# A recommender kernel: gathers by quarters, features made beside the second GRU layer, dense stage begun without the session feature

**Profiler page.** One profiled execution on the slowest core, in us unless ns is written; L12 is line 12 of the kernel. 1 busy time (PEld: TensorE's weight loads), 2 busy tenths in 40 slices (PEclk: granted clock), 3 DMA queues, 4 the chain that ended last, 5 costly groups with the idle time before them and its releaser, 6 DMA issues.

```text
span 1268.0 us, 12936 instructions
## 1 busy us (share of the span) xinstructions
PE 1039.1 (82%) x3590; PEld 483.8 (38%) x3590; DVE 680.1 (54%) x1103; ACT 530.2 (42%) x764; POOL 470.6 (37%) x438
## 2 busy tenths in 40 slices
PE   1476586665759896994859999789979999999997
PEld 0122232222223232232213333223326777777774
DVE  4042332333225574673699999998885444343441
ACT  0063343433335464563336767466773212122122
POOL 6757657777355575443680002950000000000000
PEclk9977788887779898997779999999999999999998
DMA  5979988889898899976112223122230221221210
GB/s 81 103 124 86 117 135 145 102 137 112 100 93 138 202 155 168 181 160 92 63 66 99 100 99 127 71 98 100 99 108 27 71 71 35 70 70 35 70 39 1
DMA packets 49786, 125.33 MB, mean 99 GB/s; under 512 B 13863, under 2 KB 16995, under 8 KB 49769
## 3 DMA queue, kind: packets, MB, share of 16 engines
q0 software_dynamic: 11520, 23.62, 28.4%
q1 hardware_dynamic: 33928, 85.79, 19.6%
q10 hardware_dynamic: 4320, 15.73, 3.1%
HBM read 93.44 MB, written 31.53 MB: 99 GB/s over the span
## 4 chain that ended last, share of the span: by engine, by line
PE 54%; POOL 12%; issue 10%; DMA 10%; DVE 6%; SPq 4%; ACT 2%; DVEq 0%; POOLq 0%; ACTq 0%
PE ps L612 18%; POOL work L388 11%; PE ps L497 10%; PE ps L518 6%; PE ps L501 6%; PE ps L523 5%; DMA work<-in_emb_item,ids_now 5%; DMA work<-session_x_T 4%; PE ps L642 3%; PE ps L618 2%; DVE work L951 1%; DVE XH L1009 1%; DVE work L946 1%; DMA bout<-in_bout 1%; PE ps L489 1%
## 5 line engine op out<-in xcount | busy, mean ns | idle before, releaser
L388 POOL DMA_INDIRECT work<-in_emb_item,ids_now x312 | 307.2, 985 | 122.0 <-issue 102.4
L497 PE MATMUL ps<-work,wx 128*128 128x512 f32 x480 | 263.5, 677 | 34.7 <-DMA work<-session_x_T 16.2
L938 DVE SCALAR_TENSOR_TENSOR work<-ps,bhh,XH 128x512 f32<-128x512 f32 x60 | 45.0, 751 | 222.8 <-ACT XH L711 219.8
L518 PE MATMUL ps<-h,wh 64*128 64x512 f32 x480 | 138.3, 653 | 29.0 <-DVE h L956 29.0
L497 PEld LDWEIGHTS ps<-work,wx 128*128 128x128 f32 x480 | 99.6, 215 | 153.6 <-issue 149.3
L523 PE MATMUL ps<-h,wh 128*128 128x512 f32 x240 | 137.9, 657 | 0.0
L489 PE MATMUL ps<-ident,work 128*128 128x128 f32 x240 | 46.2, 324 | 110.9 <-DMA work<-in_emb_item,ids_now 74.4
L501 PE MATMUL ps<-work,wx 128*64 128x512 f32 x480 | 134.9, 641 | 0.0
L612 PE MATMUL ps<-x_hi,w_lo 128*128 128x512 f32 x330 | 131.4, 398 | 1.7 <-DVE w_lo L1066 1.7
L612 PE MATMUL ps<-x_hi,w_hi 128*128 128x512 f32 x330 | 129.1, 391 | 0.0
L612 PE MATMUL ps<-x_lo,w_hi 128*128 128x512 f32 x330 | 129.1, 391 | 0.0
(11 more groups left out here) (156 smaller groups left out, 1417.7 us busy)
## 6 DMA issues: line engine op xcount, KB each, us to landing
work<-layer_h_T SPq DMA_DIRECT2D x60, 512.0 KB, 3.9
session_x_T<-work ACTq DMA_DIRECT2D x30, 512.0 KB, 5.9
layer_h_T<-h SPq DMA_DIRECT2D x120, 128.0 KB, 6.5
w1r<-in_w SPq DMA_DIRECT2D x16, 960.0 KB, 4.7
work<-session_x_T SPq DMA_DIRECT2D x28, 512.0 KB, 8.1
work<-in_emb_item,ids_now POOLq DMA_INDIRECT x312, 7.8
act_rows<-small_ids SPq DMA_DIRECT2D x60, 64.0 KB, 10.4
w2r<-in_w SPq DMA_DIRECT2D x17, 128.0 KB, 2.1
```

The costliest lines, as they stand in the source:

```text
L388: pool.indirect_dma_start(dst, None, table, bass.IndirectOffsetOnAxis(ap=idx.bitcast(U32), axis=0)).then_inc(done, 16)
L497: nc.tensor.matmul(ps_rz[f][:, c, :], wx[l][:, f, 0:2, :].rearrange("p g n -> p (g n)"), src[:, par, f ^ swap, cols], start=True, stop=Fal ...
L518: last = nc.tensor.matmul(ps_rz[f][:, c, :], wh[l][rows, 0, :], h[rows, old, c, :], start=False, stop=True, skip_group_check=True)
L938: V.scalar_tensor_tensor(t_buf[:, c, :], ps_hn(c, own), bhh[:, l, 2:3], r[l][:, c, :], ALU.add, ALU.mult)\
```

**Timings so far.**

| what | us |
|---|---|
| median of three runs | 1269.4 |
| the profiled execution's own time | 1270.18 |
| its span | 1268.0 |
| PE busy, whole span | 1039.1 (82%) |
| DVE, ACT, POOL busy | 680.1, 530.2, 470.6 |
| chain that ended last, by engine | PE 54%, POOL 12%, issue 10%, DMA 10%, DVE 6% |
| 100 to 400 us (gathers of pairs): PE busy 207.6, POOL busy 197.9, DMA share | 0.84 to 0.90 |
| 450 to 550 us (layer 0 from DRAM): DMA share | 0.93 to 0.95 |
| 700 to 800 us (layer 1): PE, DVE, ACT busy | 97.1, 93.9, 71.1 |
| 800 to 830 us (layer 1, GpSimd normalises): PE, DVE, POOL busy | 21.9, 29.7, 29.3 |
| 24 one-hot feature products (PE L581) | 5.24 |
| 8 passes of the row sums (PE L664) | 3.59 |

**Computes.**

```python
e_item = emb_item[item_id]                       # so too e_last, e_lci, e_city, e_cp, e_price, ...
pooled = max over 10 of emb_item[past_interactions]
sess = concat(emb_item[past_interactions_sess], emb_act[past_actions_sess])   # (1024, 30, 256)
sess = bigru(bigru(sess, layer 0), layer 1)      # r, z, n gates; both directions over 30 steps
pooled_sess = max over the 30 steps of sess
emb_concat = concat(e_item, pooled, e_price, e_city, e_last, e_impidx)
s = sum(emb_concat); sum_sq = s * s; sq_sum = sum(emb_concat * emb_concat)
second = 0.5 * (sum_sq - sq_sum)
concat15 = concat(15 tiles of 128: the embeddings, pooled, pooled_sess, and 4 products
                  e_item*pooled, e_item*e_last, e_item*e_lci, e_impidx*e_lii)
x = batchnorm(concat15)                          # statistics over the batch
h = relu(x @ w1.T + b1)                          # 1920 -> 1852
h = batchnorm(concat(cont, h, sum_sq, sq_sum, second, cont * cont, neighbor_prices))
out = sigmoid(relu(h @ w2.T + b2) @ wout + bout)
```

**Patch.**

1. Each quarter of a pair has its own gather semaphore, and GpSimd refills a quarter when that quarter of two pairs before has been transposed. TensorE takes the quarters 3, 0, 1, 2 between the products of a step.
2. Past columns use four ring slots instead of one, with loops unrolled.
3. The ten features are no longer transposed between the layers. Half of one goes through bank 7 after each of the first 20 items of layer 1, with ScalarE evacuating. Both columns of a step take turns on bank 6 for the candidate product.
4. The first step of layer 1 takes the last h by a copy on ScalarE; its initial state is a zero tile.
5. GpSimd keeps the four product features and the small tables; squares, normalisation and high parts go to ScalarE, low parts and statistics to VectorE, row sums to TensorE, each tied to an item of layer 1.
6. The first dense block takes its ten other features right after layer 1, the session feature last.

The diff, cut to its core:

```diff
-            def gather_pair(j, par, first=False):
-
-                nc.gpsimd.tensor_copy(ids_now[:, par, :], ids_ok[:, bass.ds(j * (2 * BT), 2 * BT)]).then_inc(s_now, 1)
+            def gather_pair(j, par, slot, first=False):
+
+                nc.gpsimd.tensor_copy(ids_now[:, slot, :], ids_ok[:, bass.ds(j * (2 * BT), 2 * BT)]).then_inc(s_now, 1)
                 pool.wait_ge(s_now, j + 1)
                 pool.sem_inc(s_tick_pool, 1)
-                for f in range(2):
-                    for b in range(BT):
-                        gather(ring[:, par, f, b, :], ids_now[:, par, f * BT + b:f * BT + b + 1], d["emb_item"],
-                               s_gath[par])
-
-            gather_pair(0, 0)
-            gather_pair(1, 1)
-            with pool.Fori(1, PAIRS // 2) as i:
-                for u in range(2):
-                    j = i * 2 + u
-                    pool.wait_ge(s_t, (j - 1) * 4)
-                    gather_pair(j, u)
-            pool.wait_ge(s_t, (PAIRS - 2) * 4)
-            gather_pair(PAIRS - 1, 0)
+                for q in range(4):
+                    if not first:
+                        pool.wait_ge(s_t, (j - 2) * 4 + q + 1)
+                        pool.sem_inc(s_tick_pool, 1)
+                    half, f = q // 2, q % 2
+                    for b in range(4 * half, 4 * half + 4):
+                        gather(ring[:, par, f, b, :], ids_now[:, slot, f * BT + b:f * BT + b + 1], d["emb_item"],
+                               s_gath[par][q])
+
+            gather_pair(0, 0, 0, True)
+            gather_pair(1, 1, 1, True)
+            with pool.Fori(0, (PAIRS - 3) // 4) as i:
+                for u in range(4):
+                    gather_pair(i * 4 + 2 + u, u % 2, (u + 2) % 4)
+            gather_pair(PAIRS - 1, 0, 2)
...
             def past_column(k):
-                pool.wait_ge(s_fpool, k)
-                nc.gpsimd.tensor_copy(ids_now[:, 1, 0:BT], ids_ok[:, bass.ds((k + T) * BT, BT)]).then_inc(s_fnow, 1)
-                pool.wait_ge(s_fnow, k)
-                pool.sem_inc(s_tick_pool, 1)
+                if k > 4:
+                    pool.wait_ge(s_fpool, k - 3)
                 for b in range(BT):
-                    gather(ring[:, 0, 0, b, :], ids_now[:, 1, b:b + 1], d["emb_item"], s_fring)
+                    gather(ring[:, k % 4 // 2, k % 2, b, :], col(T + k)[:, b:b + 1], d["emb_item"], s_fring[k % 4])
...
             G = nc.gpsimd
-            steps = [0]
-
-            def link(ins):
-
-                ins.then_inc(s_pw, 1)
-                steps[0] += 1
-                pool.wait_ge(s_pw, steps[0])
-
-            pool.wait_ge(s_fe[0], 5)
-            pool.wait_ge(s_fe[1], 5)
-            for o, a, b in ((X_INTER, X_ITEM, X_POOL), (X_ILAST, X_ITEM, X_LAST), (X_ILC, X_ITEM, X_LCI),
-                            (X_IMPL, X_IMP, X_LII)):
-                last = G.tensor_tensor(XH[:, o, :], XH[:, a, :], XH[:, b, :], ALU.mult)
-            last.then_inc(s_feat, 1)
-
-            x0, x1 = REFERENCE_TILES[0:2]
-            link(G.tensor_tensor(acc[:, 0, :], XH[:, x0, :], XH[:, x1, :], ALU.add))
-            link(G.tensor_tensor(acc[:, 1, :], XH[:, x0, :], XH[:, x0, :], ALU.mult))
-            link(G.tensor_tensor(sq, XH[:, x1, :], XH[:, x1, :], ALU.mult))
-            for x in REFERENCE_TILES[2:6]:
-                link(G.tensor_tensor(acc[:, 1, :], acc[:, 1, :], sq, ALU.add))
-                link(G.tensor_tensor(acc[:, 0, :], acc[:, 0, :], XH[:, x, :], ALU.add))
-                link(G.tensor_tensor(sq, XH[:, x, :], XH[:, x, :], ALU.mult))
-            G.tensor_tensor(acc[:, 1, :], acc[:, 1, :], sq, ALU.add).then_inc(s_acc, 1)
+            for o, a, b, done in ((X_INTER, X_ITEM, X_POOL, 12), (X_ILAST, X_ITEM, X_LAST, 12),
+                                  (X_ILC, X_ITEM, X_LCI, 12), (X_IMPL, X_IMP, X_LII, BLOCKS)):
+                pool.wait_ge(s_fe, done)
+                G.tensor_tensor(XH[:, o, :], XH[:, a, :], XH[:, b, :], ALU.mult).then_inc(s_feat, 1)
...
-            for k in range(FD - 1):
-                x = XH[:, NS + k, :]
-                link(G.tensor_scalar(x, x, ac[:, 0, NS + k:NS + k + 1], std[:, NS + k:NS + k + 1], ALU.mult, ALU.add))
-                if k < EARLY:
-                    link(G.tensor_copy(x_hi[:, k, :], x))
-                    G.tensor_tensor(x_lo[:, k, :], x, x_hi[:, k, :], ALU.subtract).then_inc(s_plo, 1)
...
-                if q == 0:
-                    pe.wait_ge(s_gath[par], w_gath)
+                pe.wait_ge(s_gath[par][q], w_gath)
...
-            for q in range(4):
-                transpose_quarter(q, 0, 256, q + 1)
+            for q in range(2):
+                transpose_quarter(q, 0, 64, q + 1)
             pe.wait_ge(s_parts, 16 * 16)
             with pe.Fori(0, OWN // 2) as i:
                 for u in range(2):
                     S = i * 2 + u
-                    w_gath = (i + (u + 1) // 2 + 1) * 256
+                    w_now, w_next = i * 64 + 64, (i + (u + 1) // 2 + 1) * 64
+                    transpose_quarter(2, u, w_now, S * 4 + 3)
                     pe.wait_ge(s_oh, S + 1)
-                    for c in range(C):
-
-                        pe.wait_ge(s_ev, S * 4 + 2 * c + 3)
-                        x_product(0, c, u, S * 2 + c, xe)
-
-                        if c == 1:
-                            transpose_quarter(1, 1 - u, w_gath, S * 4 + 6)
-                        h_product(0, c, S * 2 + c, 0, u)
-                        transpose_quarter(2 * c, 1 - u, w_gath, S * 4 + 2 * c + 5)
-                    transpose_quarter(3, 1 - u, w_gath, S * 4 + 8)
-
+                    pe.wait_ge(s_ev, S * 4 + 3)
+                    x_product(0, 0, u, S * 2, xe)
+                    transpose_quarter(3, u, w_now, S * 4 + 4)
+                    h_product(0, 0, S * 2, 0, h[:, u, 0, :])
+                    transpose_quarter(0, 1 - u, w_next, S * 4 + 5)
+                    pe.wait_ge(s_ev, S * 4 + 5)
+                    x_product(0, 1, u, S * 2 + 1, xe)
+                    transpose_quarter(1, 1 - u, w_next, S * 4 + 6)
+                    h_product(0, 1, S * 2 + 1, 0, h[:, u, 1, :])
...
+            def feature_half(j):
+
+                k, half = j // 2, j % 2
+                slot = FEATURES[k][0]
+                if j == 0:
+                    pe.wait_ge(s_fgath, 16 * BT * 5)
+                    pe.wait_ge(s_foh, 1)
+                else:
+                    pe.wait_ge(s_fe, j)
+                if k < 6:
+                    if slot == G_POOL:
+                        pe.wait_ge(s_fpool, NPAST)
+                    for q in range(4):
+                        last = nc.tensor.transpose(ps_t[:, q * P:(q + 1) * P], E[:, slot, 4 * half + q, :], ident[:])
+                else:
+                    rows = slice(32 * (k - 6), 32 * (k - 6) + 32)
+                    for part_k in range(3):
+                        last = nc.tensor.matmul(ps_t, emb_tab[rows, part_k, :],
+                                                feat_oh[rows, half * CW:(half + 1) * CW], start=(part_k == 0),
+                                                stop=(part_k == 2), tile_position=(32 * (k - 6), 0))
                 last.then_inc(s_ft, 1)
-            for k in range(2):
-                pe.wait_ge(s_fe[k], 5)
-
-            with pe.Fori(T // 2, T) as i:
-                for u in range(2):
-                    S = i * 2 + u
-                    pe.wait_ge(s_xs[u], (i - (FROM_DRAM // 2 - 1)) * 32)
-                    for c in range(C):
-                        x_product(1, c, u, S * 2 + c, xs)
-                        h_product(1, c, S * 2 + c, 1, u)
-
+
+            def row_sums(i):
+
+                pe.wait_ge(s_fe, BLOCKS)
+                pe.wait_ge(s_sq, i + 1)
+                for at, src in ((0, XH[:, REFERENCE_TILES[i], :]), (64, squares[:, i, :])):
+                    for half in range(2):
+                        o = at + 32 * half
+                        last = nc.tensor.matmul(ps[o:o + 1, 7, :], ones[:], src[:, half * CW:(half + 1) * CW],
+                                                start=(i == 0), stop=(i == 5), tile_position=(0, o),
+                                                skip_group_check=True)
+                last.then_inc(s_rows, 1)
+
+            for S in range(T, 2 * T):
+                pe.wait_ge(s_xs[S % 2], (S // 2 - 7) * 32)
+                for c in range(C):
+                    N = 2 * S + c
+                    j = N - 2 * T
+                    if S == T:
+                        pe.wait_ge(s_xc, 2 * c + 2)
+                    x_product(1, c, S % 2, N, xs)
+                    h_product(1, c, N, 0, zero[:] if S == T else h[:, S % 2, c, :])
+                    if j < BLOCKS:
+                        feature_half(j)
+                    elif SQUARES + 2 <= j < SQUARES + 14 and j % 2 == 0:
+                        row_sums((j - SQUARES - 2) // 2)
...
-            pe.wait_ge(s_embn, 1)
-            pe.wait_ge(s_max, 2 * T + 2)
-            table_product(0, 16, 2, 6)
-
             pe.wait_ge(s_lo, 1)
```

(222 more changed lines are left out.)

198 lines of the change are left out of this document (64 added, 134 removed).

**Predicted.** The prediction took the time to lie in gathers, the rest of layer 0, between the layers, layer 1 and the dense stage; gains of 17 + 14 + 23.6 + 9 + 11 = 75 us gave 1195 us, between 1172 and 1224.

**After the run.** Change in run time: +2.4%.

The changed kernel takes 1298.0 us (median of four runs, 1296.37 to 1298.33) against 1268.0 us for the kernel before in the same comparison (1264.64 to 1270.22): a ratio of 1.024, 95% interval 1.020 to 1.028. It is 30 us slower, where 1195 us and a gain of 75 us were forecast. Its profiled execution has a span of 1296.5 us against 1268.0 us.

What follows compares the result with a forecast made beforehand.

Steps and rivals of the forecast that it cites:

- Layer 1: From first to last product of layer 1: 327.7 us falls to 319 us with the added TensorE work, gaining 9 us.
- Gathers: GpSimd's indirect DMAs in layer 0: waiting per quarter removes most of the 23.1 us wait for whole pairs, gaining 17 us.
- The rest of layer 0: Steps 16 to 29, waiting for item loads, and the last pooled maxima: gathers start earlier, bytes stay, gaining 14 us.
- Between the layers: From the first feature transpose to the first product of layer 1: these 23.6 us leave this place.
- the dense stage: The 7.6 us before the first dense product and 3.6 us of row sums behind it go, gaining 11 us.
- The way to the slower side: Layer 0: unthrottled gathers make each of fourteen loads cost 20.39 us, 130 us more, ending near 1330 us; slower 0.03.

**Why the prediction was wrong.**

The main cause of the measured outcome is an order in two queues. In the first 20 items of layer 1 (an item is one column of one step) every feature half goes through one PSUM bank, a buffer that TensorE writes and ScalarE empties. TensorE will not overwrite the bank before ScalarE has evacuated it; ScalarE had the evacuation behind the gates of the newest recurrent product; and TensorE had the next input and recurrent products behind the next feature half. So the stages that used to overlap ran one after another, at 183.9 us for 20 items, and the changed kernel took 1298.0 us. With the evacuation moved ahead of the gates, and nothing else altered, the same items take 111.9 us and the kernel 1225.7 us, which is 3.2% faster than the kernel before (0.968, 0.963 to 0.974). The Trainium skill, in "Perfetto Trace Analysis", section "Matmuls", advises that independent groups of matmuls rotate through PSUM banks so that an evacuation overlaps the next group; the trace agrees that a single bank is where the ring closes, and the run adds that a single bank is enough if the evacuation stands early in its queue.

Point by point, in differences between the two traces:

| step of the forecast | forecast us | measured us |
|---|---|---|
| layer 0, to the end of its last h | -31 | +6.1 |
| between the layers | -23.6 | -25.8 |
| layer 1, first to last product | -9 | +57.5 |
| dense stage, with the gap ahead of it | -11 | -9.2 |
| sum | -75 | +28.6 |

- **Layer 1** is the step that failed most, by 66 us. The forecast added what each engine would have to do (60 items at 4.84 us, 8.5 us of transposes, 5.2 us of look-ups, 7 us of row sums, 8 us of allowance) to 319 us. It never followed one feature half through both queues. With the order mended the layer takes 906.12 - 594.53 = 311.6 us from first to last product, so the sizes were sound: without the 8 us allowed for VectorE the sum is 311 us, and TensorE was busy for 311.0 us of that stretch. What was missing was the edge from gates to evacuation to feature half to the next product.
- **Gathers.** That GpSimd's wait for whole pairs (23.1 us) would go was right: the last quarter of the last pair of gathered item columns is transposed at 350.08 us instead of 379.70 us, 29.6 us earlier where 17 us were forecast.
- **The rest of layer 0**, forecast at a further 14 us gained, gave all of it back. Of the lead of 30 us 3 are left when step 16 starts (403.07 us before, 399.94 us after), at step 17 the changed kernel is 9 us behind (418.90 against 428.33 us), and at the last h 6.1 us. GpSimd's pauses had left the DMA engines some room (a share of 0.87 from 60 to 200 us, 0.98 in the changed kernel; in the 11 us ahead of the last store of items 0.76 and 0.99), and stores and loads now pay for it: that store landed 3.6 us after its issue before and 24.8 us after it in the changed kernel, and two steps took 28.4 and 26.9 us, where one without a wait takes 11 us. The kernel before had such waits as well, so that from step 16 to the last h the two kernels are only 9.2 us apart (184.8 and 194.0 us); most of the loss, 26.5 us, lies between the last quarter and step 16, where the chain of waits stands on that store and then, for 15.4 us, on a small load queued behind it. With nine of the ten past columns not fetched, no load was waited for after step 16. With the past columns fetched one at a time, the waits moved to later steps and 8.4 us came back. With the next gathers held until the last store had landed, that store took 11.1 us, against 25.2 us on the same chip without the hold; the 7.5 us that still lie between 11.1 and 3.6 us are then the backlog of gathers already issued, or the chip, which no run tells apart. The Trainium skill, in "DMA: Bandwidth & Descriptors", section "Issuing engines are not separate DMA queues", says that transfers started from any engine run on the same 16 DMA engines and interleave; these waits agree with it.
- **Between the layers** and **the dense stage** came out as forecast, within 2.2 us each.
- **The way to the slower side** named the right danger for layer 0 (gathers without a brake make the loads dear) and overstated it: two steps of fourteen were hit, by 33 us in sum and not 130 us. It was not the way that made the kernel slower; without the ring of waits in layer 1 the kernel would have been faster all the same.

What stays open: how much of layer 0 a better order of its queues would give. Every loosening of one wait there brought another later, and the last h began between 585.6 and 586.1 us in four variants: past columns fetched one at a time, the same with the evacuation moved ahead, that with the gathers held for the last store, and nine past columns left out. In the three of them that fetch all past columns, VectorE waited 5.7 to 6.1 us for a past column's gather some 8 us ahead of that h, as it waited 6.6 us in the kernel before; so the last pooled maxima may set the end there, which no run tests. The runs with past columns left out or with the gathers held were made on chips where the gathers take longer, so their times can't be set against the others.

**What to carry to other kernels.**

When work is moved beside a pipelined loop, adding up the engines' busy times is not enough: follow one piece of it through every in-order queue and ask what stands ahead of it there, and whether that waits for something behind it. An evacuation that frees a buffer belongs ahead of the work that depends on the newest product, not behind it. And before the pauses of a DMA-issuing engine are removed, look at which stores and loads they leave room for.

**What the runs showed of the hardware.**

In the slow items TensorE, busy for only 35 of 50 us, was also granted a lower clock. Windows of the changed kernel, then of the one with the evacuation ahead of the gates (the third number from the end is the granted clock):

```profile
650.00:700.00 50.00, 35.33 (x99) 11.97 (x99) 26.58 (x41) 23.53 (x36) 0.00 (x0) 0.89 0.18 63
```

```profile
650.00:700.00 50.00, 49.56 (x152) 14.95 (x151) 44.45 (x62) 34.15 (x53) 7.87 (x3) 1.00 0.25 89
```

The granted clock was 0.89 on average, between the levels of 1.2 and 2.4 GHz, after TensorE had idled in every item; it was 1.00 where it did not idle. The four passes of an input product took up to 3.68 us there (at 736.60 us in the timeline) instead of 1.88 us. So a ring of waits costs more than its waits: over the same 20 items TensorE was busy for 136.9 of 184 us (592 to 776 us) in the ring and for 111.0 of 112 us (594 to 706 us) without it, so that 46 of the 72 us were idle time and 26 us slower products.

And the time of a gather differed with the chip: with the same code for the pairs, the median gather took 11.5 to 12.0 us in the runs on one chip and 16.5 to 17.4 us on two others, the last quarter was transposed at 351 to 352 us and near 366 us, and the kernel before took 1265.4 us against 1283.1 and 1286.0 us.
